# Groups of four in the spectral stage and the convolution, and unread identity products on TensorE at stage borders

### What is the reference?

```
def layer_input(x): return jnp.maximum(_layernorm(x, axis=-1), 0.0)
# 0, spectral: U are the eigenvectors of the normalised Laplacian
_, U = jnp.linalg.eigh(L_norm)
agg = jnp.einsum('mn,bnd->bmd', U.T, h)
h1 = jax.nn.relu(agg @ W1 + b1)
x = x + jnp.einsum('nm,bmd->bnd', U, h1 @ W2 + b2)
# 1, expansion to 256 features, batchnorm, relu, contraction, batchnorm
x = x + _batchnorm(relu(_batchnorm((A_hat @ h) @ W1.T + b1)) @ W2.T + b2)
# 2, two graph convolutions, then LSTMs over windows of 1 to 4 nodes
h = jax.nn.relu(jnp.einsum('ts,bsh->bth', adj, x @ Wg0 + bg0))
h = jax.nn.relu(jnp.einsum('ts,bsh->bth', adj, h @ Wg1 + bg1))
for p in range(1, 5): h = h.at[:, idx(p), :].set(lstm_last(p, windows(h, p)))
x = x + h
# 3, attention with four heads, masked by adj
attn = softmax(q @ k.T / sqrt(32) + mask);  x = x + attn @ v
```

### Which lines change?

The spectral stage and the convolution go in quads, four groups at a time, unrolled. Each product uses four banks: products 1 and 3 share the first four, products 2 and 4 the last four. More buffers come from a region that is free then. The relu after the convolution goes from ScalarE to GpSimd. `keep_clock` adds products of a bf16 identity with itself that nothing reads, at four stage borders and in the eigenvector stage. Buffer declarations and the like are left out here.

```diff
@@ -791,10 +792,14 @@
         mm(P[2][:,2*N:3*N],Z[:,:],refl[:,:],start=False).then_inc(ev('reflector_products'),1)
         t.wait_ge(ev('leaf_sign'),1)
         mm(P[4][:,0:1],ones[0:1,:],leaf[0:1,0:1]).then_inc(ev('leaf_sign_everywhere'),1)
+        t.wait_ge(ev('twisted'),1)
+        net.keep_clock(t,P[7],9)
         t.wait_ge(ev('eigenvalue_diagonal'),1)
         mm(P[5][:,0:N],ones[:,:],wide[:,0:N]).then_inc(ev('eigenvalue_row'),1)
+        net.keep_clock(t,P[7],14)
         t.wait_ge(ev('Y_ready'),1)
         t.transpose(P[0][:,0:N],Y[:,:],I[:,:]).then_inc(ev('Y_T_psum'),1)
+        net.keep_clock(t,P[7],1)
         t.wait_ge(ev('QT_ready'),1)
         t.wait_ge(ev('Y_T'),1)
         mm(P[2][:,0:N],QT[:,:],Yt[:,:]).then_inc(ev('X_psum'),1)
@@ -807,10 +812,12 @@
             mm(P[2][:,0:N],Xn[:,:],Xn[:,:]).then_inc(ev('A_times_X'),1)
             t.wait_ge(ev('W_ready'),q+1)
             mm(P[1][:,0:N],Xn[:,:],A_X[:,:]).then_inc(ev('X_times_W'),1)
+            net.keep_clock(t,P[7],2)
             t.wait_ge(ev('correction'),q+1)
 
             mm(P[1][:,0:N],XTn[:,:],G[:,:])
             mm(P[2][:,0:N],G[:,:],XTn[:,:]).then_inc(ev('X_times_E'),1)
+            net.keep_clock(t,P[7],2)
         t.wait_ge(ev('U_ready'),2)
         net.tensor(t)
 
@@ -909,6 +921,11 @@
     for q in range(first,last):
         if q: eng.wait_ge(ev('weights_T_psum'),q+2)
         eng.dma_start(s.Wn[:,:,:],A['L2_gnn_Wih' if q%2==0 else 'L2_gnn_Whh'][q//2].rearrange("(g p) d -> p g d",p=N)).then_inc(ev('lstm_weights_in'),16)
+  def gpsimd_gcn(s,eng):
+
+    for g in range(NG):
+        eng.wait_ge(s.ev('conv_out'),g+3)
+        eng.tensor_scalar(s.R2[:,g*C:(g+1)*C],s.conv_cb[g%4][:,:],0.0,None,ALU.max).then_inc(s.ev('conv_gcn'),1)
   def gpsimd_windows(s,eng):
 
     ev=s.ev
@@ -1035,24 +1052,26 @@
+    def spectral_copy(g):
+        v.wait_ge(ev('spectral_product1'),g+1)
+        v.tensor_copy(s.spectral_zb[g%4][:,:],P[g%4][:,:]).then_inc(ev('spectral_mixed'),1)
+    def spectral_stats(g):
+        v.wait_ge(ev('spectral_x'),g+3)
+        s.ln_stats(v,xN,g)
+    for g in range(4): spectral_copy(g)
+    for it in range(NQ):
+        quad=range(4*it,4*it+4)
+        for g in quad:
+            v.wait_ge(ev('spectral_product3'),g+1)
+            tt(g4(s.spectral_ob[g%4][:,:]),g4(P[g%4][:,:]),b4(s.b2bc),ALU.add).then_inc(ev('spectral_out'),1)
+        if it==NQ-1: s.layer_inverse(v,2,0)
+        for g in quad:
+            v.wait_ge(ev('spectral_product4'),g+1)
+            tt(X(g),X(g),P[4+g%4][:,:],ALU.add).then_inc(ev('spectral_x'),1)
+        if it==NQ-1: copy_z('expand_',0)
+        for g in quad:
+            if it<NQ-1: spectral_copy(g+4)
+            spectral_stats(g)
@@ -1095,22 +1114,22 @@
+    for it in range(NQ):
+        quad=range(4*it,4*it+4)
+        for g in quad:
+            v.wait_ge(ev('conv_product1'),g+1)
+            v.tensor_copy(s.conv_zb[g%4][:,:],P[g%4][:,:]).then_inc(ev('conv_mixed'),1)
+        for g in quad:
+            v.wait_ge(ev('conv_product2'),g+1)
+            tt(g4(s.conv_yb[g%4][:,:]),g4(P[4+g%4][:,:]),b4(s.bg0t),ALU.add).then_inc(ev('conv_y'),1)
+        if it==0: s.layer_inverse(v,3,1)
+        for g in quad:
+            v.wait_ge(ev('conv_product4'),g+1)
+            if it: v.wait_ge(ev('conv_gcn'),g-3)
+            tt(g4(s.conv_cb[g%4][:,:]),g4(P[4+g%4][:,:]),b4(s.bg1t),ALU.add).then_inc(ev('conv_out'),1)
@@ -1279,15 +1298,20 @@
+    def spectral_h(g):
+        if g>=4: a.wait_ge(ev('spectral_product1'),g-3)
+        for b in range(GB):
+            i=act(s.spectral_hb[g%4][:,b*N:(b+1)*N],s.xN[:,g*C+b*N:g*C+(b+1)*N],ACT.Relu,bias=s.nmr[:,g*GB+b:g*GB+b+1],scale=s.rsd[:,g*GB+b:g*GB+b+1])
+        i.then_inc(ev('spectral_h'),1)
+    for g in range(4): spectral_h(g)
...
+    for it in range(NQ):
+        if it<NQ-1:
+            for u in range(3): spectral_h(4*it+4+u)
+        for g in range(4*it,4*it+4):
+            a.wait_ge(ev('spectral_product2'),g+1)
+            act(s.spectral_rb[g%4][:,:],P[4+g%4][:,:],ACT.Relu,bias=s.bcol('L0_gnn_b1')).then_inc(ev('spectral_relu'),1)
+        if it<NQ-1: spectral_h(4*it+7)
@@ -1324,25 +1348,25 @@
+    def conv_h(g):
+        if g>=4: a.wait_ge(ev('conv_product1'),g-3)
+        for b in range(GB):
+            i=act(s.conv_hb[g%4][:,b*N:(b+1)*N],s.xN[:,g*C+b*N:g*C+(b+1)*N],ACT.Relu,bias=s.nmr[:,g*GB+b:g*GB+b+1],scale=s.rsd[:,g*GB+b:g*GB+b+1])
+        i.then_inc(ev('conv_h'),1)
+    for g in range(4): conv_h(g)
...
+    for it in range(NQ):
+        quad=range(4*it,4*it+4)
+        if it==NQ-2: s.last_scales(a,3)
+        if it<NQ-1:
+            for u in range(3): conv_h(4*it+4+u)
+        for g in quad:
+            a.wait_ge(ev('conv_y'),g+1)
+            act(s.conv_rb[g%4][:,:],s.conv_yb[g%4][:,:],ACT.Relu).then_inc(ev('conv_relu'),1)
+        for g in quad:
+            a.wait_ge(ev('conv_product3'),g+1)
+            act(s.conv_ob[g%4][:,:],P[g%4][:,:],ACT.Copy).then_inc(ev('conv_copied'),1)
+        if it<NQ-1: conv_h(4*it+7)
@@ -1462,20 +1486,22 @@
+    for it in range(NQ):
+        quad=range(4*it,4*it+4)
+        for g in quad:
+            t.wait_ge(ev('spectral_h'),g+1)
+            mix(P[g%4],s.spectral_hb[g%4],s.U[:,:]).then_inc(ev('spectral_product1'),1)
+        for g in quad:
+            t.wait_ge(ev('spectral_mixed'),g+1)
+            if it: t.wait_ge(ev('spectral_x'),g-1)
+            mm(P[4+g%4][:,:],s.W0a[:,:],s.spectral_zb[g%4][:,:]).then_inc(ev('spectral_product2'),1)
+        for g in quad:
+            t.wait_ge(ev('spectral_relu'),g+1)
+            mix(P[g%4],s.spectral_rb[g%4],s.W0b[:,:]).then_inc(ev('spectral_product3'),1)
+        for g in quad:
+            t.wait_ge(ev('spectral_out'),g+1)
+            mm(P[4+g%4][:,:],s.UT[:,:],s.spectral_ob[g%4][:,:]).then_inc(ev('spectral_product4'),1)
+    t.wait_ge(ev('spectral_x'),NG)
@@ -1487,6 +1513,7 @@
             mm(P[2+u][:,:],s.W1T[:,0,:],s.zb[u][:,:])
             mm(P[4+u][:,:],s.W1T[:,1,:],s.zb[u][:,:]).then_inc(ev('expand_product2'),1)
     t.sem_inc(ev('contract_product'),2)
+    s.keep_clock(t,P[7],26)
     with t.Fori(0,NP) as it:
         for u in range(2):
             t.wait_ge(ev('contract_out'),2*it+u+1)
@@ -1501,20 +1528,24 @@
+    s.keep_clock(t,P[5],9)
+    for it in range(NQ):
+        quad=range(4*it,4*it+4)
+        for g in quad:
+            t.wait_ge(ev('conv_h'),g+1)
+            mix(P[g%4],s.conv_hb[g%4],s.adjT[:,:]).then_inc(ev('conv_product1'),1)
+        for g in quad:
+            t.wait_ge(ev('conv_mixed'),g+1)
+            if it: t.wait_ge(ev('conv_out'),g-1)
+            else: t.wait_ge(ev('residual_x'),NG+2)
+            mix(P[4+g%4],s.conv_zb[g%4],s.Wg0[:,:]).then_inc(ev('conv_product2'),1)
+        for g in quad:
+            t.wait_ge(ev('conv_relu'),g+1)
+            mix(P[g%4],s.conv_rb[g%4],s.adjT[:,:]).then_inc(ev('conv_product3'),1)
+        for g in quad:
+            t.wait_ge(ev('conv_copied'),g+1)
+            mm(P[4+g%4][:,:],s.Wg1[:,:],s.conv_ob[g%4][:,:]).then_inc(ev('conv_product4'),1)
+    s.keep_clock(t,P[0],11)
@@ -1561,6 +1593,9 @@
     with t.Fori(0,NP-2) as it:
         for u in range(2): s.tensor_round(t,2*it+u,u)
     for g in range(NG-4,NG): s.tensor_round(t,g,g%2)
+  def keep_clock(s,t,bank,n):
+
+    for _ in range(n): t.matmul(bank[:,:].rearrange("p (b j) -> p b j",b=GB),lhsT=s.Ib[:,:],rhs=s.Ib[:,:].unsqueeze(1).broadcast_to([N,GB,N]),start=True,stop=True)
   def tensor_hT(s,t,g,u,bank):
 
     t.wait_ge(s.ev('attention_h'),g+1)
```

More of the change, by code:

```diff
@@ L289, in _ @@
         for first,last in ((0,FIRST_GROUPS),(FIRST_GROUPS,NG)): net.gpsimd_scales(eng,3,first,last)
+        net.gpsimd_gcn(eng)
         net.gpsimd_windows(eng)
@@ L823 @@
 NP=NG//2
+NQ=NG//4
 FIRST_GROUPS=12
@@ L871, in allocate @@
     s.Ib=sb("Ib",[N,N],BF)
+    s.spectral_hb,s.spectral_zb,s.spectral_rb=(t+[slot(25+2*k+u) for u in range(2)] for k,t in enumerate((s.hb,s.zb,s.rb)))
+    s.spectral_ob=s.ob+[slot(31),slot(15)]
     s.cb=[slot(11+u) for u in range(2)]
+    s.conv_hb,s.conv_zb,s.conv_yb=(t+[slot(25+2*k+u) for u in range(2)] for k,t in enumerate((s.hb,s.zb,s.yb)))
+    s.conv_rb,s.conv_ob,s.conv_cb=(t+[slot(2*k+u) for u in range(2)] for k,t in enumerate((s.rb,s.ob,s.cb)))
     s.gt=[[slot(13+4*u+k) for k in range(4)] for u in range(2)]
@@ L1097, in vector @@
     for u in range(2): residual(0,NP-1,u)
-    copy_z('conv_',0)
     for u in range(2): residual_stats(0,NP-1,u)
     v.sem_inc(ev('conv_out'),2)
[L1102 to L1113, removed]
+    for it in range(NQ):
[11 more added lines that the diff above has]
+            tt(g4(s.conv_cb[g%4][:,:]),g4(P[4+g%4][:,:]),b4(s.bg1t),ALU.add).then_inc(ev('conv_out'),1)
     v.sem_inc(ev('lstm_hidden'),2)
@@ L1281, in ahead @@
             s.act_ln(a,it+1,stage,(u,))
[L1282 to L1287, removed]
-    a.wait_ge(ev('biases'),1)
-    with a.Fori(0,NP-1) as it: relu_a(it,True)
-    relu_a(NP-1,False)
+    def spectral_h(g):
[4 more added lines that the diff above has]
+    for g in range(4): spectral_h(g)
```

(9 more changed lines are left out.)

### What does the profiler show before the change?

How to read it: one execution, slowest core, us unless ns; L and a number is a source line. 1 busy time by engine, 2 the same in 40 slices (tenths; PEclk the granted TensorE clock), 3 DMA queues, 4 the chain that set the end, 5 groups by cost and what they waited for, 6 DMA issues and landing times.

```text
span 1390.5 us, 21788 instructions
## 1 busy us (share of the span) xinstructions
PE 1008.1 (73%) x5403; PEld 632.4 (45%) x5403; DVE 983.2 (71%) x3979; ACT 725.7 (52%) x2037; POOL 354.1 (25%) x1155
## 2 busy tenths in 40 slices
PE   3666666666534234068887778899999999689997
PEld 1444444445522123045553466444466544456665
DVE  8777888888888998965687844344455655677786
ACT  1333444444425243534566567686566544477775
POOL 4035555666625666000100010001022410100000
PEclk9999999999999998569999789999999999799999
DMA  5000000000020000000000000000000000000011
GB/s 155 1 0 1 1 1 1 1 2 1 2 55 1 0 1 1 1 1 0 0 0 0 0 1 0 0 0 0 0 1 0 0 0 1 1 16 23 23 30 32
DMA packets 16662, 12.37 MB, mean 9 GB/s; under 512 B 666, under 2 KB 14531, under 8 KB 16579
## 3 DMA queue, kind: packets, MB, share of 16 engines
q1 hardware_dynamic: 16578, 11.49, 3.0%
HBM read 7.23 MB, written 4.19 MB: 8 GB/s over the span
## 4 chain that ended last, share of the span: by engine, by line
PE 56%; DVE 27%; issue 8%; ACT 5%; POOL 2%; DMA 1%; DVEq 1%; ACTq 0%; POOLq 0%
PE P L1459 30%; PE P L714 13%; DVE arena L369 2%; DVE arena L489 2%; PE P L1608 2%; DVE bst_all L934 2%; ACT hb L1243 2%; DVE arena L494 1%; DVE arena L487 1%; DVE bcol L388 1%; PE P L1601 1%; PE P L1614 1%; PE P L1579 1%; PE P L1597 1%; DVE scal L357 1%
## 5 line engine op out<-in xcount | busy, mean ns | idle before, releaser
L1459 PE MATMUL P<-arena,WT 128*128 128x336 f32 (+2 forms) x792 | 302.2, 542 | 4.1 <-ACT L1346 2.9
L1459 PEld LDWEIGHTS P<-arena,WT 128*128 128x128 f32 x792 | 149.7, 190 | 150.9 <-issue 119.1
L714 PE MATMUL P<-arena 1*128 1x127 f32 (+62 forms) x504 | 150.8, 428 | 89.3 <-DVE arena L369 87.1
L1354 ACT ACTIVATE arena<-P,bl 128x512 f32<-128x512 f32 (+1 forms) x252 | 152.4, 635 | 61.2 <-PE P L1459 55.2
L714 PEld LDWEIGHTS P<-arena 1*128 1x128 f32 x504 | 122.1, 308 | 131.3 <-DVE arena L366 120.5
L653 ACT ACTIVATE arena<-arena 1x127 f32<-1x127 f32 (+62 forms) x126 | 32.3, 256 | 165.8 <-DVE arena L380 155.5
L923 POOL COPY arena<-arena 128x336 f32<-128x336 f32 (+1 forms) x40 | 43.4, 1096 | 267.3 <-PE P L1459 146.7
L1243 ACT ACTIVATE hb<-xN,nmr,rsd 128x128 f32 (+1 forms) x192 | 78.4, 481 | 42.5 <-PE P L1459 30.6
L201 POOL TENSOR_SCALAR lf<-lf 1x1 f32<-1x1 f32 x210 | 86.8, 413 | 21.9
L714 PE MATMUL P<-arena,Ib 128*128 128x46 bf16 (+1 forms) x318 | 35.5, 273 | 64.0 <-ACT arena L683 63.4
L714 PE MATMUL P<-I,bcol 128*1 128x128 f32 (+62 forms) x252 | 47.8, 287 | 35.5 <-DVE bcol L388 35.5
(11 more groups left out here) (500 smaller groups left out, 2532.5 us busy)
## 6 DMA issues: line engine op xcount, KB each, us to landing
out_dram<-xN SPq DMA_DIRECT2D x16, 256.0 KB, 2.3
Wn<-in_L_gnn_Wih_dram SPq DMA_DIRECT2D x4, 256.0 KB, 2.7
Wn<-in_L_gnn_Whh_dram SPq DMA_DIRECT2D x4, 256.0 KB, 2.6
Wqkv<-in_L_gnn_W_dram SPq DMA_DIRECT2D x1, 192.0 KB
W1n<-in_L_gnn_W_dram SPq DMA_DIRECT2D x1, 128.0 KB
W2n<-in_L_gnn_W_dram SPq DMA_DIRECT2D x1, 128.0 KB
Wg<-in_L_gnn_Wg_dram SPq DMA_DIRECT2D x2, 64.0 KB
adj<-in_adj_dram SPq DMA_DIRECT2D x1, 64.0 KB, 1.8
```

What stands on the lines that cost most here:

```text
L714: def mm(o,l,r,start=True,stop=True): return t.matmul(o,lhsT=l,rhs=r,start=start,stop=stop)
L1354: act(s.gt[u][gate][:,0:cols],P[4*u+gate][:,0:cols],f,bias=s.bl[:,4*(p-1)+gate:4*(p-1)+gate+1]).then_inc(ev('lstm_gates'),1)
L1459: def mm(o,l,r,start=True,stop=True,**k): return t.matmul(o,lhsT=l,rhs=r,start=start,stop=stop,**k)
```

### How fast was the old version?

| | before |
|---|---|
| median of 3 runs | 1395.27 us |
| profiled execution, its own time | 1392.23 us |
| its span | 1390.5 us |
| mean granted TensorE clock | 0.953 |
| busy: TensorE / VectorE / ScalarE / GpSimd | 1008.1 / 983.2 / 725.7 / 354.1 us |
| chain that ended last: TensorE / VectorE | 56% / 27% |
| GpSimd copy 128x336 (L923), mean of one | 1096 ns |

### What did the forecast say?

TensorE was taken as the limit of the spectral stage and the convolution, with gaps. The terms 15 - 4 + 2.5 + 10.7 - 1.5 gave 22.7 us, so 1372 us, range 1362 to 1382.

### Faster or slower?

The kernel now needs 2.6% less time.

| | before | after |
|---|---|---|
| median | 1394.01 us (4 runs, 1391.34 to 1395.79) | 1356.95 us (4 runs, 1355.5 to 1359.02) |
| ratio | | 0.9737, 95% interval 0.9713 to 0.9760 |
| span of the profiled execution | 1390.5 us | 1356.3 us |
| mean granted TensorE clock | 0.953 | 0.967 |
| busy: TensorE / VectorE / ScalarE / GpSimd | 1008.1 / 983.2 / 725.7 / 354.1 us | 1009.0 / 983.1 / 714.8 / 380.3 us |

The kernel became 37 us faster; 1372 us with a range of 1362 to 1382 had been forecast. TensorE's listed busy time is the same, but 27.1 us of it now go to the 87 products that nothing reads; the products that count took 981.9 us instead of 1008.1.

The account below looks back on a forecast made before the run.

Parts of the forecast that it names:

- the main term: Spectral stage and convolution: with four groups in flight, TensorE's waits for ScalarE go away, 15 us from 16 pairs.
- The gain per pair: Spectral stage and convolution: about 0.95 us a pair, the wait seen before the second product with W0b.
- Why TensorE waited: Spectral stage and convolution: TensorE waits for ScalarE's relu; four groups in flight let ScalarE's moves run during other groups' products.
- The fills: Start of each stage: it fills more slowly, product 2 standing behind four first products; 4 us in all lost.
- The border to the expansion: End of the spectral stage: ScalarE is free four last products earlier, so the gap before the expansion shrinks about 2.5 us.
- The identity products: Eigenvectors, contraction, start of convolution, LSTM and start of attention: filling idle TensorE time gives the full clock, 10.7 us together.
- The relu on GpSimd: After the convolution: the last four relus end later on GpSimd and hold up the LSTM by about 1.5 us.
- The prediction's way to a slower kernel: Waits covered by equal ones, fills 7 us, relu's tail 3, identity products delaying transposes 2.5: 1407 us; slower given 0.03.

### Why was the prediction wrong: right direction, the main term less than half its size?

The main cause of the 37 us is that TensorE no longer waits in the spectral stage and the convolution. Two groups take 7.01 and 7.08 us where a pair took 9.35 and 9.31. The quads without any identity product took 1362.95 us, 29.9 us less than before; the identity products alone in the kernel before took 1388.38 us, 4.5 us less. The changed kernel, with both, took 1356.95 us. So the direction and the mechanism of the main term, waits that go away with more groups in flight, were right, and its size was not.

**The gain per pair was the step that failed.** The prediction took 0.95 us a pair, 15 us from 16 pairs, from the one wait that the row of TensorE's third product showed in the spectral stage; for the convolution too, whose rows it had quoted with 0.55 and 0.90 us, 1.45 in all. The periods show 2.34 and 2.23 us a pair, together 8 x 2.34 + 8 x 2.23 = 36.6 us in full operation. The idle time that the profile lists before an instruction is not all that a wait costs. In the spectral pair the lists show 0.48 and 0.95 us, 1.43 in all, of the 2.34 us that the period lost; the other 0.91 us lay inside rows that count as busy. The trace before had the dense pace, in the contraction:

```profile
748.66 1.02 PE L1459 MATMUL P<-hb,W2T 128*128 128x512 f32 x2
749.52 1.02 PE L1459 MATMUL P<-yb,W2T 128*128 128x512 f32 x2
750.38 1.02 PE L1459 MATMUL P<-hb,W2T 128*128 128x512 f32 x2
```

These rows of two instructions of 512 columns follow each other every 0.86 us, although each row is listed as 1.02 us. Eight such instructions make 3.44 us for the two wide products of a pair, and if 128 columns cost a quarter, the 32 narrow ones make 3.44 more. That is an estimate of 6.9 us, and the period of 9.35 against it would have forecast 2.4 us a pair. In the Trainium skill, the page "Perfetto Trace Analysis", section "Identifying the Most-Contended Engine", says that matmul busy time is a poor measure of how near TensorE is to its limit, since matmuls are pipelined. The runs agree: the same 5403 instructions are listed as 1008.1 us busy in the kernel before and as 993.5 us in the quads without identity products, at nearly the same mean clock (0.953 and 0.955).

**Why TensorE waited** the prediction had half right. It named ScalarE's relus and credited the four groups in flight. Two things do it, and neither is enough. In pairs, ScalarE did a normalisation of 1.64 us between the two relus; with only that order changed, the kernel took 1375.26 us (17.6 us faster) and a spectral pair 8.13 us. With four groups but one normalisation before each relu the kernel took 1373.05 us, identity products included, about 16 us more than the changed kernel, and TensorE still waited 0.64 and 0.95 us within its third product. Quads with three normalisations, then four relus, then the fourth normalisation have both. In pairs with ScalarE's order changed, a wait of 0.48 us for VectorE stayed in the spectral stage and one of 0.55 us for ScalarE in the convolution; the quads have neither. Loops written out and the relu on GpSimd in pairs gave 1391.6 against 1392.88 us, no difference that can be measured; quads with the relu left on ScalarE were not run.

**The fills**, the slower start of each stage, were forecast at 4 us and cost 1.5, because the identity products paid for part of them. Spectral: 56.68 us from first product to last, less 4 x 14.01, is 0.6; before, 75.03 less 8 x 9.35 was 0.2. Convolution: 59.60 less 4 x 14.15 is 3.0; before, 76.38 less 8 x 9.31 was 1.9. In the quads without identity products the two are 2.4 and 3.2 us (58.43 and 59.80 less the same), 3.5 more than before: for the quads by themselves the forecast was about right.

**The border to the expansion** was to shrink by 2.5 us, and the expansion instead took 3.2 us longer (61.46 against 58.29). The supposed gap was read off the chain of waits, which ran through other engines between 682 and 689 us; TensorE's last spectral product ended at 686.16 us, not at 682 as the table of stretches before the prediction has it, and TensorE stood only 0.97 us before the expansion, and 1.23 after the change. What was overlooked is that the last quad leaves 16 statistics (3.18 us) on VectorE, where the last pair left 8 (1.64 us). VectorE's signal that lets TensorE start the expansion's second product stands behind them: with 8 it cost no wait (0.18 us), with 16 it cost 1.68 us, and with the signal alone put ahead of the 16 the wait was 0.17 us. In the Trainium skill, "TensorE: Matmul & The Clock Gate", table at the top, gives VectorE a queue of 8 instructions in strict order. The trace agrees in kind and not to the number: the product started 1.03 us after the first of the 16 statistics, when at most six had started, so the signal passed with ten or more still to come, and not eight. The quads without identity products lost 1.5 us there (59.79); the other 1.7 us is the low clock, at which eight products took 5.35 us instead of 3.67.

**The identity products** (the unread products on TensorE) were to give 10.7 us. Alone they gave 4.5 (ratio 0.9961, 0.9947 to 0.9976), on top of the quads 6.0 between the medians. Item by item, the forecast, then what the traces show for the identity products alone and on top of the quads: eigenvectors 2.8, then 0.6 and 0.6; contraction 1.6, then 1.4 and 2.1; start of the convolution 2, then none (79.73 us against 79.25) and 0.1; LSTM 2, then 2.0 and 1.6; attention 2.3, then none (184.50 us against 183.80) and 0.5. The spectral stage, which had no item, gained 1.2 and 1.8 us at its start, where its first 16 instructions took 2.41 us instead of 3.78; the expansion lost the 1.7 us of low clock on top of the quads. The mechanism is right where TensorE's own products set the pace: the contraction's first two products took 1.12 us instead of 2.08. It fails where they do not. The attention's first product with the query weights sped up from 2.08 to 1.13 us, and ScalarE could not use it. The chain of waits after the change, 1174 to 1180 us:

```profile
1174.22 1.65 DVE bst_all L951 x8
1175.93 0.24 POOL nt L966
...
1177.82 0.22 ACT nt L1271
1178.05 1.28 ACT L1402
1179.35 0.60 ACT arena L1419
```

Statistics, scales and a table load end at 1179.35, 6.41 us after the attention's first product; before, it was 6.85 (1213.55 less 1206.70). The 0.44 us between the two is that first product, a transpose, at the higher clock (0.65 us instead of 1.10).

**The relu on GpSimd** was to cost 1.5 us at the LSTM's start, and cost 1.8. The LSTM's first product starts 4.70 us after the convolution's last one ends (847.85 to 852.55), where it was 2.87. The prediction went by 1096 ns as the time of a GpSimd copy of 128x336, but that mean mixes two shapes: 871 ns for 24 copies of 128x336 and 1434 ns for 16 of 128x512. The relu is of 128x512: it takes 1487 ns on GpSimd (the last four 5.84 us) and took 631 ns on ScalarE. So the term came near on a figure that was not that of the relu's shape. In the Trainium skill, "GPSIMD Engine Reference", section "Engine selection", one-input operations are said to run at about line rate on GpSimd; this measurement, 2.4 times ScalarE's, differs, and the measurement decides.

The prediction's way to a slower kernel, 1407 us, had the waits covered by others of equal length. In full operation TensorE has no wait left in the quads, so it did not come about.

### What carries over to other kernels?

For a stage in which one engine should be the limit, take the period of one round, start to start, and subtract the same instructions at their dense pace from a stretch of the same trace where nothing waits. That difference is the most that can be won there; the idle time listed before an instruction is only part of it. Before buffering deeper, look at what stands in the queue of the engine that releases the waiting one: here a change of ScalarE's order alone gave 17.6 us, and without it the changed kernel lost about 16 of its 37 us. A higher clock is worth only what TensorE's products weigh in the chain that ends the stage.

### What did the runs show of the hardware that was not expected?

- The same gaps gave different clocks. At the start of the expansion, the changed kernel and the one without identity products have the same code and the same idle times (1.23, 0.38 and 1.68 us). The granted clock was 0.50 from 674 to 676 us in the first and 1.00 at the same place (675 to 677 us) in the second, and the eight products there took 5.35 and 3.67 us. It is not the identity products by themselves: the quads with ScalarE's old order have them too, waited 1.67 us at that place, and ran the eight products in 3.67 us at 1.00. Each is one trace.
- Identity products held the clock up only in part in the eigenvector stage, where it was 0.50 before. It was 0.84 at 590 to 595 us, 0.66 at 595 to 600, 1.00 at 600 to 605 and 0.86 at 605 to 610. Products of the two corrections took 0.49 us instead of 0.80, but the last pair of them ran at the low level again (0.80 us, as in the kernel before).
